# Delta layer's triangular solve: packed 64-row blocks and 32x32 block transposes on the vector engine

## The chip, the cores and the metric

The kernel runs on the eight cores of one Trainium2 chip. Every core runs the same program on its own half of one batch element (256 rows of width 256, of which the core stores 128). The metric is device time in microseconds of the slowest of the eight cores; the median of the runs is what counts.

The engines go by short names. PE is TensorE (its matmuls), DVE is VectorE, ACT is ScalarE, POOL is GpSimd, SP issues the DMAs. Each engine works through its own instruction queue in order, and a wait on a semaphore holds everything queued behind it on that engine.

## What is computed

The network has eight layers (attention and feed-forward in turn). The change lies in the third, a gated delta rule with 32 heads, key size 48 and value size 96:

```python
def step(S, inp):
    qt, kt, vt, gt, bt = inp
    S = S * jnp.exp(gt)[..., None, None]
    mem = jnp.einsum('bhk,bhkv->bhv', kt, S)
    delta = (vt - mem) * bt[..., None]
    S = S + jnp.einsum('bhk,bhv->bhkv', kt, delta)
    o = jnp.einsum('bhk,bhkv->bhv', qt * scale, S)
    return (S, o)
```

The kernel does not step through time. For each head and each block of 128 tokens it forms a strictly triangular 128x128 matrix (AT, the transposed copy), inverts identity minus that matrix, and applies the inverse to the values.

## The kernel before

**Rounds.** The delta layer's 32 heads are taken four at a time (GH = 4), which gives NG = 8 groups; with two token blocks of 128 a group has NV = 8 matrices. `rounds` runs i from -1 to 8 on every engine. In round i three things go side by side: the front work of group i+1 (names a_ and p_: projections, convolution, norms, the matrices AT and PT), the solve of group i (names l_), and the back work of group i-1 (names t_ and o_: values, state, output). Round -1 has only front work, round 0 has no back work, round 7 has no front work, round 8 has only back work.

**The solve.** It doubles block sizes, LEVELS = 2, 4, 8, 16, 32, 64, in six levels numbered 0 to 5. ZT holds the transposed inverse, a full 128x128 tile per matrix in fp32, eight matrices in a row of the buffer. One level, for each half q of the eight matrices, is this chain:

1. PE turns ZT (l_turn, line 1548: four 128x128 transposes per half into PSUM).
2. ACT copies every second block of columns to SBUF as Z (l_z, line 1757).
3. PE multiplies Z by AT (l_x, line 1572), as two 64x64 tiles per matrix at the low levels.
4. ACT copies the product to X (l_x, line 1765).
5. PE multiplies X by ZT (l_y, line 1582).
6. DVE writes the masked result into ZT (l_level, line 1958, a copy under a mask).

Before level 0, POOL resets ZT to the identity (a_reset, line 1857) and DVE writes the first off-diagonal (a_start, line 1948). After level 5, ZT is the stationary operand of t_zv (line 1599) and t_zrest (line 1622).

**Order of the work.** The order on each engine is written out by hand in its `one_round`: each level of the solve is followed or preceded by a fixed piece of front or back work. On PE, between step 3 and step 5 of level 0 stands p_project(i+1, 1) (line 1490); at level 1 t_state (1607) and t_read (1615); at level 2 t_zrest, a_transpose (1499) and t_out (1629); at level 3 a_gate (1515) and a_back (1506); at level 4 a_late (1525 to 1530), o_turn (1636) and a_kk (1537); at level 5 a_kq (1543). After level 5 come o_project(i-1) (1644), which waits until ACT has written yT (o_turn on ACT, line 1782), and p_project(i+2, 0). On DVE the convolution (p_conv, line 1900) stands around levels 0 and 1, t_write0 (1963, 1964) behind level 0, t_rest (1968 to 1970) behind level 1, a_unit (1922) ahead of level 3 and a_gate (1931) behind it, o_gated (1988) ahead of level 4. On ACT, p_tap (line 1719), on whose result the convolution waits, stands behind l_z of level 0. The chain t_zv, t_write0, t_state, t_read, t_rest, t_zrest, t_write1, t_out is one dependency from engine to engine.

**At the start of the layer** POOL clears eleven buffers (line 1877) while DVE works through a chain of 128x64 operations for the gates (`dve_all`, lines 1318 to 1352), and p_project(0, 1) stands on PE behind the two places where PE waits for that chain.

## Time and profile before

| what | value |
| --- | --- |
| median of three runs | 1004.14 us (1001.6 to 1004.51) |
| profiled execution, span of its slowest core (core 4) | 1003.5 us |
| spans of the eight cores | 984.8 to 1003.5 us |
| busy on core 4 | PE 772.1, weight loads 674.3, DVE 595.7, ACT 370.1, POOL 272.9 us |
| the delta layer's head part on core 4 | about 200 to 607 us |
| one full round in it (rounds 1 to 5) | 43.35 us |

A span runs from the first to the last instruction of a core. Times of rows are microseconds from the start of the span of the core that the row belongs to; the lengths in the rows are of one instruction, or of a merged run of like instructions ("x8"). The matmuls' ends are modelled, so a PE that looks full need not be at its best rate.

### The profile page before, as it was taken

Reading aid. Unit: us, or ns where it says so; the run is one execution under the profiler, and the core shown is the slowest. Engines: PE = TensorE matmul, PEld = TensorE weight load, DVE = VectorE, ACT = ScalarE, POOL = GpSimd, SP = SyncE. Lnnn points to the kernel's source line nnn. Section 1 sums busy time; section 2 is a strip of 40 time slices with the busy share of each in tenths; the row PEclk is TensorE's granted clock in tenths of the full one; section 3 lists DMA queues with packets and bytes.
Section 4 is the critical chain, followed back from the end, with each engine's and each line's share of the span. In section 5 each row is a group of like instructions: output and inputs, shape, how many; then the busy total and the mean of one; then the engine's idle time right before and its main releaser. Section 6 shows DMA issues by size and latency. Waiting matters only on the chain. (4 is left out here: it accounts for less than half of the span.)

```text
span 1003.5 us, 17744 instructions; the slowest of 8 cores (984.8 to 1003.5 us)
## 1 busy us (share of the span) xinstructions
PE 772.1 (77%) x7093; PEld 674.3 (67%) x7107; DVE 595.7 (59%) x1238; ACT 370.1 (37%) x848; POOL 272.9 (27%) x182
## 2 busy tenths in 40 slices
PE   4994777446999999999999956445487777589687
PEld 2773577436888898989888845323477777557477
DVE  2434688595566767676675433642588878644243
ACT  1422444214555445554534314301344444213121
POOL 1003266253123031231301004000466666310000
PEclk9755799757799999999999876657699999955579
DMA  1003342211101101010100002101154444100354
GB/s 40 1 1 104 97 131 89 48 41 48 50 2 49 63 12 57 18 49 18 49 18 18 2 16 95 51 27 43 64 173 130 136 127 127 33 13 1 94 194 137
DMA packets 27515, 61.83 MB, mean 62 GB/s; under 512 B 7317, under 2 KB 10250, under 8 KB 27306
## 3 DMA queue, kind: packets, MB, share of 16 engines
q1 hardware_dynamic: 27434, 60.70, 19.4%
q8 instruction: 57, 0.93, 0.4%
q14 instruction: 24, 0.20, 0.1%
HBM read 60.56 MB, written 0.13 MB: 60 GB/s over the span
## 5 line engine op out<-in xcount | busy, mean ns | idle before, releaser
L602 POOL TENSOR_TENSOR m_w_l<-m_w_ffn,m_w_h 128x768 fp32r<-128x768 f32 x65 | 124.1, 1931 | 102.9 <-ACT m_w_h L572 102.7
L258 POOL TENSOR_TENSOR b_rstd<-b_ve,minus_half 128x2 f32<-128x2 f32 (+1 forms) x18 | 12.5, 697 | 286.3 <-DVE b_ve L208 284.5
L1757 ACT COPY dh_Z<-psum 128x256 f32<-128x256 f32 x96 | 35.1, 373 | 115.3 <-PE psum L1548 112.9
L1900 DVE SCALAR_TENSOR_TENSOR dh_conv<-psum,dh_w,dh_conv 128x255 f32<-128x255 f32 (+2 forms) x144 | 60.1, 473 | 27.3 <-ACT dh_conv L1719 26.6
L477 PE MATMUL psum<-m_x_h,m_w_h 128*128 128x256 f32 x300 | 63.6, 295 | 9.5 <-POOL m_w_l L496 6.7
L477 PE MATMUL psum<-m_x_l,m_w_h 128*128 128x256 f32 x300 | 62.6, 291 | 0.0
L477 PE MATMUL psum<-m_x_h,m_w_l 128*128 128x256 f32 x300 | 62.4, 291 | 0.0
L1958 DVE COPY_PREDICATED dh_ZT<-dh_masks,psum 128x256 f32<-128x256 int32 x96 | 43.4, 490 | 26.2 <-PE psum L1582 24.7
L622 DVE TENSOR_TENSOR m5f_h_l<-m5f_hidden,m5f_h_h 128x256 fp32r<-128x256 f32 x50 | 42.6, 852 | 27.1 <-ACT m5f_h_h L589 27.1
L613 DVE TENSOR_TENSOR m5f_silu<-m5f_silu,m_combine_rows 128x256 f32<-128x256 f32 x50 | 56.9, 1138 | 1.4 <-ACT m5f_silu L582 1.4
L553 PE MATMUL psum<-m_w_h,m5f_h_h 128*128 128x256 f32 x100 | 31.6, 316 | 31.8 <-DVE m5f_h_l L622 31.8
L1548 PE MATMUL psum<-ident,dh_ZT 128*128 128x128 f32 x384 | 53.3, 284 | 3.3 <-DVE dh_ZT L1958 3.1
L1572 PEld LDWEIGHTS psum<-dh_Z,dh_AT 64*64 64x64 f32 (+1 forms) x1408 | 46.9, 134 | 10.7 <-ACT dh_Z L1757 8.2
L477 PEld LDWEIGHTS psum<-m_x_h,m_w_h 128*128 128x128 f32 x300 | 49.0, 200 | 7.0 <-issue 6.8
L572 ACT CAST m_w_h<-m_w_ffn 128x768 fp32r<-128x768 f32 x65 | 53.5, 824 | 0.1
L1572 PE MATMUL psum<-dh_Z,dh_AT 64*64 64x32 f32 (+2 forms) x1408 | 52.5, 219 | 0.6
L1582 PE MATMUL psum<-dh_ZT,dh_X 64*64 64x32 f32 (+2 forms) x1408 | 51.8, 218 | 1.2 <-ACT dh_X L1765 1.1
L1582 PEld LDWEIGHTS psum<-dh_ZT,dh_X 64*64 64x64 f32 (+1 forms) x1408 | 46.2, 132 | 8.3 <-issue 3.1
L589 ACT CAST m5f_h_h<-m5f_hidden 128x256 fp32r<-128x256 f32 x50 | 20.3, 406 | 78.1 <-DVE m5f_hidden L618 78.1
L477 PEld LDWEIGHTS psum<-m_x_h,m_w_l 128*128 128x128 f32 x300 | 49.1, 201 | 0.0
L477 PEld LDWEIGHTS psum<-m_x_l,m_w_h 128*128 128x128 f32 x300 | 48.9, 200 | 0.0
L1548 PEld LDWEIGHTS psum<-ident,dh_ZT 128*128 128x128 f32 x384 | 45.0, 147 | 4.9 <-DVE dh_ZT L1958 4.7
(490 smaller groups left out, 1961.5 us busy)
## 6 DMA issues: line engine op xcount, KB each, us to landing
m_w_ffn<-in_ffn SPq DMA_DIRECT2D x100, 384.0 KB, 3.1
dh_w<-in_w_head SPq DMA_DIRECT2D x8, 780.0 KB, 4.3
dh_w_gate<-in_w_gatehead SPq DMA_DIRECT2D x8, 384.0 KB, 5.0
dh_w_out<-in_w_ohead SPq DMA_DIRECT2D x8, 384.0 KB, 3.0
dw_w_ffn<-in_ffn SPq DMA_DIRECT2D x6, 384.0 KB, 5.8
sel_mu<-in_mu SPq DMA_DIRECT2D x1, 1024.0 KB
bias_w_qkv<-in_w_qkv SPq DMA_DIRECT2D x1, 768.0 KB
m1r_select<-in_select SPq DMA_DIRECT2D x1, 600.0 KB, 5.3
```

The lines of the kernel that those rows point to most:

```text
L477: last = pe.matmul(self.gu[:, j % GUS, g, :], a[:, (g * KC + k) * P:(g * KC + k + 1) * P], b[:, k, :], start=n == 0 and k == 0, stop=n == ...
L553: last = pe.matmul(acc[:, n, :], a[:, n * P:(n + 1) * P], b[:, GU:], start=False, stop=False)
L572: act.copy(w_part[j % depth][HI][:], w[:, j % depth, :]).then_inc(w_hi, 1)
L602: pool.tensor_tensor(part[LO][:], w[:, j % depth, :], number(part[HI][:]), ALU.subtract).then_inc(w_lo, 1)
L613: dve.tensor_tensor(s[:, c, :], s[:, c, :], combine_rows[:, j * rows // chunks, :], ALU.mult).then_inc(scaled, 1)
L622: dve.tensor_tensor(h[LO][:, c, :], hidden[:, c, :], number(h[HI][:, c, :]), ALU.subtract).then_inc(h_lo, 1)
L1548: last = pe.transpose(tile_of(L, n, P), ZT[g % 3][:, n, :], core.ident[:])
L1572: last = pe.matmul(halves(q)[od, n % GH, packed_ev], AT[g % 3][ev, n, od], Z[ev, n, packed_ev], start=True, stop=True)
L1582: last = pe.matmul(halves(q)[ev, n % GH, packed_ev], X[od, n, ev], pairs(zt, LEVELS[lv], 1)[:, 0] if ev == od else zt[:, 0], start=True, s ...
L1757: act.copy(packed(Z[:, q * GH:(q + 1) * GH, :], m), pairs(L[:, q, :].rearrange("p (n c) -> p n c", n=GH), m, 0)).then_inc(s["z_ready"], 1)
L1900: last = dve.scalar_tensor_tensor(out, src, tap_of(m, c, TAPS - 1 - back), out, ALU.mult, ALU.add)
L1958: dve.copy_predicated(pairs(ZT[g % 3][:, q * GH:(q + 1) * GH, :], m, 1), packed(mask_of(1 + lv, GH), m), packed(halves(q), m)).then_inc(s[ ...
```

## The change

ZT is no longer turned by PE at each level. A new buffer own_ZT holds only the two 64-row diagonal blocks of each matrix, packed in 64 columns, twice buffered. Z, its block-wise transposed copy, is made by DVE: after each masked copy of levels 0 to 3, and twice after a_start, DVE waits for its own masked copy and transposes 128x256 elements in 32x32 blocks. Up to block size 32 that is the whole transposed copy that the next level needs. PSUM tiles and ACT copies of levels 0 to 4 have half as many columns (`quarters` in place of `halves`). Only for level 5 PE transposes the low 64-row block (l_turn, now once a round, 64x64), and ACT copies it (l_z_top). Level 5's result no longer goes through DVE: ACT copies it to ZT (l_top), after it has put the two diagonal blocks there (l_diag). On ACT both stand at the end of the round, ahead of o_turn. On PE l_turn stands behind a_kk. The first off-diagonal is written by two masked copies of 64 rows each in place of one of 128 rows. ZT, now two buffers in place of three, has to be cleared at the start (two more POOL memsets); X is half as wide; one more constant is loaded.

```diff
-    AT, PT, ZT = three("AT", [P, NV, P]), three("PT", [P, NV, P]), three("ZT", [P, NV, P])
-    Z = sb("Z", [P, NV, P // 2])
-    X = sb("X", [P, NV, P])
+    two = lambda name, shape: [sb(f"{name}{e}", shape) for e in range(2)]
+    AT, PT, ZT = three("AT", [P, NV, P]), three("PT", [P, NV, P]), two("ZT", [P, NV, P])
+    own_ZT, Z = two("own_ZT", [P, NV, HALF]), two("Z", [P, NV, HALF])
+    top_Z = sb("top_Z", [HALF, NV, HALF])
+    X = sb("X", [P, NV, HALF])
...
+        def l_turn(g):
             for q in range(2):
-                pe.wait_ge(s["zt_ready"], level(g, lv, q))
-                l_turn(g, q)
+                pe.wait_ge(s["zt_ready"], lower(g, LAST - 1, q))
+                for n in half(q):
+                    last = pe.transpose(halves(q)[low_rows, n % GH, :], own_ZT[g % 2][low_rows, n, :], core.ident[low_rows, low_rows])
+                last.then_inc(s["zr_ready"], 1)
...
         def one_round(i, l_too, t_too, a_too):
-            if l_too:
-                l_start(i)
...
-                if l_too and lv < NL - 1:
-                    l_next(i, lv)
                 if lv == 2 and a_too:
                     a_transpose(i + 1, 1)
                 if lv == 3 and a_too:
                     a_back(i + 1)
                 if lv == 4 and a_too:
                     a_kk(i + 1)
+                if l_too and lv == LAST - 1:
+                    l_turn(i)
...
-        def l_z(g, lv):
-
-            m = LEVELS[lv]
-            for q in range(2):
-                act.wait_ge(s["zr_ready"], level(g, lv, q))
-                act.copy(packed(Z[:, q * GH:(q + 1) * GH, :], m),
-                         pairs(L[:, q, :].rearrange("p (n c) -> p n c", n=GH), m, 0)).then_inc(s["z_ready"], 1)
-
...
+        def l_z_top(g):
+
+            for q in range(2):
+                act.wait_ge(s["zr_ready"], top(g, q))
+                act.copy(top_Z[:, four(q), :], halves(q)[low_rows]).then_inc(s["topz_ready"], 1)
...
+        def l_diag(g):
+
+            if g < 2:
+                act.wait_ge(s["filled"], FILLED)
+            for rows in (low_rows, high_rows):
+                last = act.copy(ZT[g % 2][rows, :, rows], own_ZT[g % 2][rows])
+            last.then_inc(s["diag_ready"], 1)
+
+        def l_top(g):
+
+            for q in range(2):
+                act.wait_ge(s["y_ready"], level(g, LAST, q))
+                act.copy(ZT[g % 2][low_rows, four(q), high_rows], halves(q)[low_rows]).then_inc(s["top_ready"], 1)
...
+            if l_too:
+                l_diag(i)
+                l_top(i)
             if t_too:
                 o_turn(i - 1)
...
         for buf in (qk[0], qT[0], kT[0], X, state, qk[1], qT[1], kT[1], qk[2], qT[2], kT[2]):
             pool.memset(buf[:], 0.0).then_inc(s["filled"], 1)
+        for buf in ZT:
+            pool.memset(buf[:], 0.0).then_inc(s["filled"], 1)
...
-            odd = lambda ap: ap[:, :, 1:P:2]
-            dve.copy_predicated(odd(ZT[g % 3][:]), mask_of(0, NV), odd(AT[g % 3][:])).then_inc(s["zt0_ready"], 1)
+            for rows in (low_rows, high_rows):
+                last = dve.copy_predicated(own_ZT[g % 2][rows, :, 1:HALF:2], mask_of(0, NV, rows),
+                                           AT[g % 3][rows, :, rows.start + 1:rows.stop:2])
+            last.then_inc(s["zt0_ready"], 1)
+            at("zt0_ready", g)
+            for q in range(2):
+                dve.transpose(Z[g % 2][:, four(q), :], own_ZT[g % 2][:, four(q), :]).then_inc(s["z_ready"], 1)
...
         def l_level(g, lv):
             m = LEVELS[lv]
+            own = own_ZT[g % 2]
             for q in range(2):
                 dve.wait_ge(s["y_ready"], level(g, lv, q))
-                dve.copy_predicated(pairs(ZT[g % 3][:, q * GH:(q + 1) * GH, :], m, 1), packed(mask_of(1 + lv, GH), m),
-                                    packed(halves(q), m)).then_inc(s["zt_ready"], 1)
+                dve.copy_predicated(pairs(own[:, four(q), :], m, 1), packed(mask_of(1 + lv, GH), m),
+                                    packed(quarters(q), m)).then_inc(s["zt_ready"], 1)
+                if lv < LAST - 1:
+                    dve.wait_ge(s["zt_ready"], lower(g, lv, q))
+                    dve.transpose(Z[g % 2][:, four(q), :], own[:, four(q), :]).then_inc(s["z_ready"], 1)
```

## Rows read from the trace of the kernel before

**Rows 1.** The page's first part: busy time, share of the span, instructions, per engine.

```profile
PE 772.1 (77%) x7093; PEld 674.3 (67%) x7107; DVE 595.7 (59%) x1238; ACT 370.1 (37%) x848; POOL 272.9 (27%) x182
```

**Rows 2.** Spans and mean granted TensorE clock of two cores.

```profile
core 3: 1000.9 us, clock 0.837
core 4: 1003.5 us, clock 0.831
```

**Rows 3.** Round 3 by stretches, core 4: length, PE, PEld, DVE, ACT, POOL, granted clock.

```profile
379.00:394.00 15.00, 14.14 (x226) 12.95 (x225) 14.25 (x30) 7.40 (x18) 1.82 (x1) 1.00 0.22 73
...
412.00:419.75 7.75, 7.75 (x63) 7.25 (x63) 5.14 (x10) 1.43 (x4) 0.00 (x0) 1.00 0.12 27
```

**Rows 4.** PE's timeline in round 3: start, length, line, tiles, count, [idle before].

```profile
376.40 1.04 PE L1548 MATMUL psum<-ident,dh_ZT 128*128 128x128 f32 x8
...
391.76 1.10 PE L1622 MATMUL psum<-dh_rest,dh_ZT 128*128 128x96 f32 x8 [0.55 <-DVE dh_rest L1969]
...
413.83 1.14 PE L1582 MATMUL psum<-dh_ZT,dh_X 64*64 64x64 f32 x16
414.90 2.86 PE L1644 MATMUL psum<-dh_w_out,dh_yT 128*128 128x256 f32 x12
...
419.75 1.03 PE L1548 MATMUL psum<-ident,dh_ZT 128*128 128x128 f32 x8
```

**Rows 5.** DVE's timeline in the same round, same columns.

```profile
378.98 2.56 DVE L1900 SCALAR_TENSOR_TENSOR dh_conv<-psum,dh_w,dh_conv 128x255 f32<-128x255 f32 x6 [3.85 <-ACT dh_conv L1719]
381.63 1.31 DVE L1958 COPY_PREDICATED dh_ZT<-dh_masks,psum 128x256 f32<-128x256 int32 x2
...
387.77 0.76 DVE L1958 COPY_PREDICATED dh_ZT<-dh_masks,psum 128x256 f32<-128x256 int32 x2
...
391.06 0.56 DVE L1969 TENSOR_TENSOR dh_rest<-dh_val,dh_rest 128x384 f32<-128x384 f32 x1
...
403.76 2.82 DVE L1988 SCALAR_TENSOR_TENSOR dh_o<-dh_o,dh_oinv,dh_silu_g 128x96 f32<-128x96 f32 x8
```

**Rows 6.** ACT's timeline in the same round, same columns.

```profile
377.03 0.81 ACT L1757 COPY dh_Z<-psum 128x256 f32<-128x256 f32 x2 [6.96 <-PE psum L1548]
...
412.22 1.21 ACT L1782 ACTIVATE dh_yT<-psum,dh_gnorm 128x256 f32<-128x256 f32 x3
```

**Rows 7.** DVE's timeline outside the layer: operations of 128x256 elements.

```profile
181.04 0.42 DVE L618 TENSOR_TENSOR m1f_hidden<-m1f_silu,psum 128x256 f32<-128x256 f32 x1
...
196.41 0.62 DVE L251 TENSOR_SCALAR b_rms_scaled<-normed,b_rstd 128x256 f32<-128x256 f32 x2 [0.34 <-POOL b_rstd L258]
```

**Rows 8.** Timelines at the layer's start: DVE, and POOL's last memset of eleven.

```profile
205.28 8.21 DVE L1324 TENSOR_SCALAR dh_t_v<-dh_t_u 128x64 f32<-128x64 f32 x1 [0.47 <-ACT dh_tab L1298]
...
212.49 0.95 POOL L1877 MEMSET dh_kT<- 128x1024 f32 x1
```

**Rows 9.** First turns of rounds 0 and 1, PE's timeline: core 3, then core 4.

```profile
251.97 1.03 PE L1548 MATMUL psum<-ident,dh_ZT 128*128 128x128 f32 x8
...
287.29 1.03 PE L1548 MATMUL psum<-ident,dh_ZT 128*128 128x128 f32 x8
...
250.22 1.03 PE L1548 MATMUL psum<-ident,dh_ZT 128*128 128x128 f32 x8
...
289.69 1.03 PE L1548 MATMUL psum<-ident,dh_ZT 128*128 128x128 f32 x8
```

**Rows 10.** Core 4 by stretches in round 0 and round 7, columns as in rows 3.

```profile
261.00:271.00 10.00, 10.00 (x100) 8.88 (x99) 4.93 (x10) 3.95 (x9) 1.87 (x1) 0.51 0.36 121
...
568.00:575.00 7.00, 7.00 (x87) 6.14 (x88) 3.12 (x11) 1.91 (x6) 1.30 (x1) 0.53 0.00 0
```

**Rows 11.** Round 7 on core 4, PE's timeline: its first turn and the t_zv behind its solve.

```profile
547.63 1.04 PE L1548 MATMUL psum<-ident,dh_ZT 128*128 128x128 f32 x8
...
577.83 1.10 PE L1599 MATMUL psum<-dh_val,dh_ZT 128*128 128x96 f32 x8 [0.52 <-DVE dh_ZT L1958]
```

More of the change, by code:

```diff
@@ L1226 @@
 NL = len(LEVELS)
+LAST = NL - 1
+HALF = P // 2
 def delta_constants(d):
@@ L1232, in delta_constants @@
     d["ones"] = np.ones((P, P), np.float32)
-    paired = lambda m: (i // m == t // m - 1)[:, (t[0] // m) % 2 == 1]
-    d["level_masks"] = np.stack([paired(m) for m in [1] + LEVELS], 1).astype(np.int32)
+    own = lambda full: full.reshape(2, HALF, 2, HALF // 2)[[0, 1], :, [0, 1], :].reshape(P, HALF // 2)
+    paired = lambda m: own((i // m == t // m - 1)[:, (t[0] // m) % 2 == 1])
+    d["level_masks"] = np.stack([paired(m) for m in [1] + LEVELS[:-1]], 1).astype(np.int32)
+    d["ident_half"] = np.tile(np.eye(HALF, dtype=np.float32), (2, 1))
 class Tables:
@@ L1544, in a_kq, with tiles_of, l_x @@
             last.then_inc(s["kq_ready"], 1)
-        def l_turn(g, q):
-            for n in half(q):
-                last = pe.transpose(tile_of(L, n, P), ZT[g % 3][:, n, :], core.ident[:])
-            last.then_inc(s["zr_ready"], 1)
-        def l_start(g):
-            at("zt0_ready", g)
-            for q in range(2):
-                if g:
-                    pe.wait_ge(s["zt_ready"], level(g - 1, NL - 1, q))
-                l_turn(g, q)
-        def tiles_of(lv):
-            m = LEVELS[lv]
-            if m < 32:
-                return [(slice(r, r + 64), slice(r, r + 64), slice(r // 2, r // 2 + 32)) for r in (0, 64)]
-            return [(slice(r, r + m), slice(r + m, r + 2 * m), slice(r // 2, r // 2 + m)) for r in range(0, P, 2 * m)]
-        def l_x(g, lv):
-            for q in range(2):
-                pe.wait_ge(s["z_ready"], level(g, lv, q))
+        def tiles_of(m):
+            if m < 32:
+                return [(slice(r, r + HALF), slice(r, r + HALF), slice(0, HALF)) for r in (0, HALF)]
+            return [(slice(r, r + m), slice(r + m, r + 2 * m), slice(0, m)) for r in (0, HALF)]
+        def l_x(g, lv):
+            m = LEVELS[lv]
+            for q in range(2):
+                pe.wait_ge(s["z_ready"], lower(g, lv, q))
+                if lv == 0 and g:
+                    pe.wait_ge(s["top_ready"], top(g - 1, q))
                 for n in half(q):
-                    for ev, od, packed_ev in tiles_of(lv):
-                        last = pe.matmul(halves(q)[od, n % GH, packed_ev], AT[g % 3][ev, n, od], Z[ev, n, packed_ev],
+                    for ev, od, _ in tiles_of(m):
+                        last = pe.matmul(quarters(q)[od, n % GH, :], AT[g % 3][ev, n, od], pairs(Z[g % 2][ev, n:n + 1, :], m, 0)[:, 0],
                                          start=True, stop=True)
@@ L1598, in t_zv @@
             for m in range(GH):
-                last = pe.matmul(part(1, m), ZT[g % 3][:, m, :], val[g % 3][:, m, :], start=True, stop=True)
+                last = pe.matmul(part(1, m), ZT[g % 2][:, m, :], val[g % 3][:, m, :], start=True, stop=True)
             last.then_inc(s["zv_ready"], 1)
@@ L1618, in t_zrest @@
         def t_zrest(g):
-            pe.wait_ge(s["zt_ready"], level(g, NL - 1, 1))
+            pe.wait_ge(s["top_ready"], top(g, 1))
             at("rest_ready", g)
             for m in range(GH):
-                last = pe.matmul(part(0, m), ZT[g % 3][:, GH + m, :], rest[:, m, :], start=True, stop=True)
+                last = pe.matmul(part(0, m), ZT[g % 2][:, GH + m, :], rest[:, m, :], start=True, stop=True)
             last.then_inc(s["zrest_ready"], 1)
@@ L1786, in one_round @@
             for lv in range(NL):
-                if l_too:
-                    l_z(i, lv)
+                if l_too and lv == LAST:
+                    l_z_top(i)
                 if a_too:
@@ L1801, in one_round @@
                     t_square(i - 1)
-                if l_too:
+                if l_too and lv < LAST:
                     l_x(i, lv)
+                if l_too and lv == LAST:
+                    l_x_top(i)
                 if lv == 1 and t_too:
@@ L1856, in a_reset @@
         def a_reset(g):
-            pool.tensor_copy(ZT[g % 3][:], core.ident[:].unsqueeze(1).broadcast_to([P, NV, P])).then_inc(s["reset"], 1)
+            if g == 0:
+                pool.wait_ge(s["const_in"], CONSTS)
+            if g >= 2:
+                pool.wait_ge(s["y_ready"], level(g - 2, LAST, 1))
+                at("diag_ready", g - 2)
+            pool.tensor_copy(own_ZT[g % 2][:], ident_half[:].unsqueeze(1).broadcast_to([P, NV, HALF])).then_inc(s["reset"], 1)
         def o_norm(g):
@@ L2017, in one_round @@
                         a_start(i + 1)
-                if l_too:
+                if l_too and lv < LAST:
                     l_level(i, lv)
```

63 lines of the change are left out of this document (44 added, 19 removed).

## Prediction, made before the changed kernel was run

> **What bounds the kernel now.** The page's totals come first: PE is busy 77% of the span, DVE 59% [rows 1]. That is an average over eight layers and says nothing of this stage. The view by cores gives the span that counts, 1003.5 us on core 4; core 3, at 1000.9, is the longest of the cores that I will call undisturbed below [rows 2]. The median of the runs, 1004.14, is 0.6 us above the profiled span, and I add that at the end.
>
> Then the stretches of one full round, round 3 of core 4, 43.35 us from turn to turn (those at 376.40 and 419.75 [rows 4]). The reader should see that two engines are full at once in its first half: from 379 to 394 PE is busy 14.1 of 15 us, and DVE 14.25 of 15 [rows 3]. In the last stretch, 412 to 419.75, PE alone is full and DVE is not [rows 3]. So PE work that is removed is worth its length only where DVE (or ACT) isn't next. That is the question to be put to each half.
>
> **The change, part by part.** I walk through round 3, with its start 376.40 as zero point for both kernels.
>
> *Removed from PE:* six groups of eight turns a round, 1.04 us each [rows 4], so 6.2 us of PE time. *Added to PE:* one group of 64x64 transposes, at half the columns about 0.55 us; bounds 0.35 and 1.07 (that of eight 64x64 products of level 5, 413.83 to 414.90 [rows 4]). I take 0.55. The Trainium skill (TensorEngine Tiling (Array Packing), Feature Incompatibilities) says that column tiling excludes the transpose mode for fp32; by that rule it would be the 1.07 of an ordinary product, and the round 0.5 us longer. No row here shows a 64x64 transpose.
>
> *Added to DVE:* ten block transposes of 128x256 a round. No row shows one. Nearest below: a one-source operation of that size, 0.31 each (0.62 for two); nearest above: the masked copy of level 0, whose destination comes in short runs, 0.73 at most (1.31 for two overlapping, first to last) [rows 5, 7]. I take 0.42 to 0.44, that of a plain two-source operation and of most masked copies of this size [rows 7], plus 0.04 for the wait on its own copy. The masked copies shrink to 128 elements, about 0.30 (0.44 at level 0).
>
> *First half, up to t_zrest.* DVE runs without a gap from the convolution's start at 378.98 to rest's end at 391.62 [rows 5], and t_zrest starts right behind it, at 391.76, after an idle PE [rows 4]. So this run of DVE sets t_zrest, not PE. The changes in it: (a) p_tap, which the convolution waits for, no longer stands on ACT behind the two Z copies (377.03 to 377.84 [rows 6]), which themselves waited for the turn; it can start right at the round's start, so the convolution starts 1.1 us earlier. (b) l_level of level 0 held DVE 1.1 us (1.31 to its last end [rows 5], less the overlap of 0.2 with the operation behind it) and will hold it 1.65: two copies of 0.44 and two transposes, the second copy overlapping the end of the first transpose. Plus 0.55. (c) l_level of level 1 held it 0.7 (0.76 to the last end [rows 5], less 0.1) and will hold it 1.4. Plus 0.7. Sum: 1.1 minus 1.25, so t_zrest starts 0.15 us later than now. Three of the six turns, 3.1 us, lie in this half: PE waits them out, mostly ahead of t_state and of t_zrest, where its idle time should grow from 0.55 to some 2.3 us.
>
> *Second half, to level 5's last product.* Three turns fall, 3.1 us at most. Against that: the transposes of level 3 stand on DVE ahead of o_gated, for which o_turn on PE waits (403.76 to 406.58 [rows 5]), plus 0.7; the new turn stands behind a_kk and its ACT copy is no longer covered by a_kk, plus 0.55 and 0.4. So l_y of level 5 ends 3.1 - 0.7 - 0.55 - 0.4 = 1.45 us earlier than 414.97 [rows 4], at 413.5.
>
> *The end of the round.* This is the place to look at. o_project waits for yT. Now ACT writes yT at 412.22 to 413.43 [rows 6], 1.5 us ahead of o_project at 414.90 [rows 4]. In the changed order o_turn stands on ACT behind l_top, and l_top waits for the last product of level 5. So behind 413.5: a copy of 0.4 (0.81 for two [rows 6]), yT 1.21, two hand-overs of 0.05, and o_project starts at 415.2 instead of 414.9. l_diag (two copies) hides under a_kq. Everything behind o_project is as now. A full round becomes 43.35 + 0.3 = 43.65 us; with rounds 1 to 6 that is plus 1.8 us. With transposes at 0.31 it is minus 0.4 a round, with 0.73 plus 2.2.
>
> *Start of the layer.* One DVE operation of 64 elements takes 8.21 us there; it ends at 213.49, just behind POOL's last memset at 213.44 [rows 8]. So POOL's memsets hold it up, and the whole gate chain, and PE behind that. Two memsets of 0.95 are added and X's is halved: plus 1.4 us on the path. The Trainium skill (GPSIMD Engine Reference, the table of the engine's specifications) states that POOL shares its SBUF interfaces with DVE operations that use two ports or two SBUF inputs; the 8.21 us agree with it. A block transpose that fell under the same rule would wait as well, which is a rival below.
>
> *Round 0* has no back work and loses one turn ahead of the round: minus 0.7 (35.32 us on core 3 now [rows 9]). *Round 7* has no front work, and its solve is a plain chain; 30.2 us from its first turn to t_zv [rows 11]. Each level exchanges a turn and an ACT copy (1.4 us) for a transpose (0.5): five times 0.9, less 1.2 for the added hops of the last level: minus 3.3.
>
> *The clock.* On core 4 round 0 took 39.47 us, on core 3 35.32 [rows 9]. The granted clock was 0.51 on core 4 from 261 to 271 [rows 10], that is the 1.2 GHz level, and it fell after a stretch in which PE did solve products and turns only, with gaps. In round 7 it fell again, to 0.53 from 568 to 575 [rows 10]. The changed round 0 has the same stretch with the turns gone, so I expect the fall on every core: plus 4.15 where it wasn't (39.47 - 35.32). In rounds 1 to 6 the new 2.3 us wait before t_zrest follows small solve products; bounds 0 and 4.15 a round; nearest is a short fall in some of them, since back work surrounds the wait: I take two rounds of six at 2 us, plus 3.9.
>
> Sum on core 3: 1000.9 + 1.8 + 1.4 - 0.7 - 3.3 + 4.15 + 3.9 = 1008.2. Core 4, which has its fall already: 1003.5 + 1.8 + 1.4 - 0.7 - 3.3 + 3.9 = 1006.6. With 0.6 from span to median: 1008.8, say **1009 us**, slower by 0.5%.
>
> **The rivals.**
>
> *Faster: the transposes are short and the clock stays up.* Place: DVE's run in the first half. If a transpose costs 0.31, a round falls by 0.4; if the clock falls in no round: 1000.9 - 2.4 + 1.4 - 0.7 - 3.3 + 0.6 = 996.5. It decides from about 0.40 us a transpose downwards, where DVE's run gets shorter than now. For it speaks that 6.2 us of PE time leave each round; against it, DVE's 14.25 of 15 us [rows 3]. At its far end PE sets the whole round and 5.3 us leave each of eight: 961, to which I give 3%.
>
> *No change: the walk holds, the clock falls in round 0 alone.* 1000.9 + 1.8 + 1.4 - 0.7 - 3.3 + 4.15 + 0.6 = 1004.9.
>
> *Much slower: the transposes wait for POOL,* as the operation of 8.21 us did [rows 8], or cost 0.73. POOL's subtraction for the gate weights falls on level 0's second transpose, that for the weights on level 3's: 1.5 to 2.2 us a round, 1009 + 6 x 2 = 1021.
>
> *The change doesn't do what it says,* say the PE turns stay long: within the terms above; 2%, near 1004.
>
> **How the numbers follow.** Forecast 0.37; no change 0.28; faster 0.24 (0.03 of it the far end); much slower 0.09; doesn't do what it says 0.02. A measurement of this kernel can tell some 0.3% (3 us) from no change, that is 1001.1 to 1007.2. The forecast's own range, 1004 to 1013, lies partly below 1007.2: I count a fifth of it, 0.07, as no change, and 0.04 of the no-change case as slower. Faster 0.24; same 0.24 + 0.07 + 0.02 = 0.33; slower 0.30 + 0.04 + 0.09 = 0.43. The range for 8 in 10 reaches from 996 (most of the faster case) to 1020 (half of the much slower one).
>
> **What would show it.** PE: no 128x128 turns, idle time before t_zrest of 2 us or more, idle time of 1.5 to 1.8 us before o_project that ends with ACT's yT. DVE: full from the convolution to rest, transposes of 0.42 to 0.44. A round of 43.4 to 43.9 us at full clock. The 64-element DVE operation at 9.6 us. A clock near 0.5 in round 0 on all cores. It would be wrong if t_zrest starts more than 1 us earlier in the round, if o_project doesn't wait, or if transposes overlapping POOL's subtractions take over 1 us.

## The result, and the profile after

The changed kernel takes 1033.37 us (median) against 1003.5 before: ratio 1.0277, interval 1.024 to 1.0315, slower by 2.8%. It was forecast slower, by 0.5%; the time lies above the range given (996 to 1020). Executions in which the cores of one die ran longer at a lower granted clock are left out of every time and ratio below.

First the page's totals and the spans of the two cores of [rows 1, 2], in the kernel after.

```profile
PE 770.6 (75%) x6773; PEld 671.7 (65%) x6787; DVE 608.3 (59%) x1310; ACT 352.3 (34%) x800; POOL 271.3 (26%) x184
...
core 3: 1031.1 us, clock 0.796
core 4: 1031.7 us, clock 0.836
```

The totals say nearly nothing: PE's busy time fell by 1.5 us although 6.2 us of turns left each round. Something made the rest of its work longer. The view by stretches, cut at the first masked copy of each round (DVE's line 1999 after, the same copy before), shows where. Columns: stretch, length, busy time of PE, PEld, DVE, ACT and POOL, granted clock, DMA share, GB/s. Core 3, the kernel before, round 3 and round 7 to the end of the heads:

```profile
367.50:410.80 43.30, 42.13 (x594) 38.77 (x594) 30.05 (x67) 21.73 (x49) 11.11 (x7) 1.00 0.13 39
...
540.80:603.80 63.00, 50.45 (x582) 44.37 (x581) 23.91 (x52) 14.72 (x39) 3.27 (x2) 0.84 0.05 14
```

Core 3, the kernel after, rounds 2, 3, 4, 5, and round 7 to the end:

```profile
331.60:383.50 51.90, 48.06 (x554) 44.21 (x553) 31.68 (x77) 19.72 (x43) 10.73 (x7) 0.77 0.09 32
383.50:431.10 47.60, 43.77 (x555) 40.32 (x554) 31.27 (x77) 19.77 (x43) 10.73 (x7) 0.86 0.10 35
431.10:474.60 43.50, 37.49 (x554) 34.28 (x553) 30.96 (x77) 19.49 (x43) 10.72 (x7) 1.00 0.11 38
474.60:526.70 52.10, 48.25 (x555) 44.41 (x554) 31.71 (x77) 19.75 (x43) 10.74 (x7) 0.77 0.10 32
...
570.20:635.30 65.10, 47.87 (x549) 41.64 (x548) 24.30 (x59) 14.81 (x39) 3.27 (x2) 0.79 0.04 13
```

Round 4 kept the full clock: PE has 37.5 us of work instead of 42.1, and the round takes 43.5 us instead of 43.3. So 4.6 us of PE work left and no time came of it. Rounds 2, 3 and 5 fell to a mean granted clock of 0.77 to 0.86 and took 47.6 to 52.1 us. Round 1 fell as well (0.81, 44.8 us); round 6 kept the full clock like round 4. The kernel before has no such round: its rounds 1 to 6 all stand at 1.00, rounds 2 to 6 at 43.3 to 43.4 us. Core 3's difference, 1031.1 - 1000.9 = 30.2 us, by parts:

| part of core 3 | forecast | measured |
|---|---|---|
| up to round 0 (249.7 and 251.4) | +1.4 | +1.7 |
| round 0 (33.7 and 35.4) | -0.7 + 4.15 | +1.7 |
| rounds 1 to 6 (257.4 and 283.4) | +1.8 + 3.9 | +26.0 |
| round 7 to the heads' end (63.0 and 65.1) | -3.3 | +2.1 |
| everything behind | 0 | -1.3 |

How a round falls: two stretches of core 4, the first half of round 4 at the full clock and 23.9 us of round 2, where the clock is down.

```profile
441.50:455.40 13.90, 10.20 (x179) 9.47 (x177) 13.35 (x32) 5.05 (x13) 1.81 (x1) 1.00 0.01 2
...
348.30:372.20 23.90, 23.39 (x197) 22.05 (x198) 14.71 (x33) 5.56 (x14) 4.11 (x2) 0.50 0.14 51
```

In the first, DVE is full (13.35 of 13.9) and PE is not. In the second it is the other way round: PE works at 1.2 GHz (0.50), is busy 23.39 of 23.9 us, and is now itself what the round waits for. PE's timeline on core 4 (columns as in rows 4), round 2 and then round 4:

```profile
346.18 1.12 PE L1571 MATMUL psum<-dh_Z,dh_AT 64*64 64x32 f32 x32
348.81 1.51 PE L1625 MATMUL psum<-dh_write_w,dh_qk 128*48 128x96 f32 x8 [1.52 <-DVE dh_write_w L2024]
350.26 1.92 PE L1581 MATMUL psum<-dh_own_ZT,dh_X 64*64 64x32 f32 x32
...
448.28 0.86 PE L1625 MATMUL psum<-dh_write_w,dh_qk 128*48 128x96 f32 x8 [1.52 <-DVE dh_write_w L2024]
...
455.38 1.10 PE L1640 MATMUL psum<-dh_rest,dh_ZT 128*128 128x96 f32 x8 [2.18 <-DVE dh_rest L2029]
...
471.98 0.63 PE L1589 MATMUL psum<-ident,dh_own_ZT 64*64 64x64 f32 x8
472.84 1.14 PE L1596 MATMUL psum<-dh_top_Z,dh_AT 64*64 64x64 f32 x16 [0.23 <-ACT dh_top_Z L1783]
...
478.72 2.64 PE L1662 MATMUL psum<-dh_w_out,dh_yT 128*128 128x256 f32 x11 [1.68 <-ACT dh_yT L1820]
```

The same t_state before, in round 3 on core 4:

```profile
385.32 0.86 PE L1607 MATMUL psum<-dh_write_w,dh_qk 128*48 128x96 f32 x8 [0.26 <-DVE dh_write_w L1964]
```

A round at the full clock has a wait of 1.52 us ahead of t_state (line 1625), 2.18 ahead of t_zrest (1640) and 1.68 ahead of o_project (1662); before there was 0.26 ahead of t_state, 0.55 ahead of t_zrest [rows 4] and none ahead of o_project. In round 2 the clock fell at 348.3, inside t_state's wait: t_state takes 1.51 us instead of 0.86, the solve's product 1.92 instead of 1.12. On core 3 the falls of rounds 1, 2, 3 and 5 lie between 0.5 us ahead of t_state's start and 2.2 us behind it. Rounds 4 and 6 had the same waits and kept the clock; what decides between rounds is not shown. DVE's timeline on core 4, its operations of both halves and the one at the start of the layer:

```profile
208.29 9.57 DVE L1328 TENSOR_SCALAR dh_t_v<-dh_t_u 128x64 f32<-128x64 f32 x1 [0.47 <-ACT dh_tab L1302]
...
445.58 0.45 DVE L2019 STREAM_TRANSPOSE dh_Z<-dh_own_ZT 128x256 f32<-128x256 f32 x1
445.95 1.22 DVE L1951 SCALAR_TENSOR_TENSOR dh_conv<-psum,dh_w,dh_conv 128x253 f32<-128x253 f32 x3
...
447.67 0.56 DVE L2024 TENSOR_TENSOR dh_write_w<-dh_write,dh_t_h 128x384 f32<-128x384 f32 x1
...
450.73 0.30 DVE L2015 COPY_PREDICATED dh_own_ZT<-dh_masks,psum 128x128 f32<-128x128 int32 x1
...
454.68 0.56 DVE L2029 TENSOR_TENSOR dh_rest<-dh_val,dh_rest 128x384 f32<-128x384 f32 x1
```

### The profile page after: what moved, and what is told of

Its sections match the earlier page's. It is cut to its first block and busy times, and to the rows that moved or that the text cites. A ratio compares the mean times of both kernels' runs of the same rounds, so it can differ in the third digit from the quotient of the medians.

```text
span 1031.7 us, 17151 instructions; the slowest of 8 cores (1009.3 to 1031.7 us)
## 1 busy us (share of the span) xinstructions
PE 770.6 (75%) x6773; PEld 671.7 (65%) x6787; DVE 608.3 (59%) x1310; ACT 352.3 (34%) x800; POOL 271.3 (26%) x184
## 5 line engine op out<-in xcount | busy, mean ns | idle before, releaser
L622 DVE TENSOR_TENSOR m5f_h_l<-m5f_hidden,m5f_h_h 128x256 fp32r<-128x256 f32 x50 | 42.7, 853 | 27.0 <-ACT m5f_h_h L589 27.0
L1897 POOL TENSOR_TENSOR dh_inv<-dh_inv,minus_half 128x16 f32<-128x16 f32 x8 | 23.2, 2904 | 106.8 <-DVE dh_inv L1966 106.8
L1571 PE MATMUL psum<-dh_Z,dh_AT 64*64 64x32 f32 (+1 forms) x1280 | 48.9, 231 | 2.5 <-DVE dh_Z L2019 2.5
L1581 PE MATMUL psum<-dh_own_ZT,dh_X 64*64 64x32 f32 (+1 forms) x1280 | 48.4, 230 | 2.0 <-ACT dh_X L1777 2.0
L1571 PEld LDWEIGHTS psum<-dh_Z,dh_AT 64*64 64x64 f32 (+1 forms) x1280 | 44.0, 147 | 9.0 <-issue 3.9
L1581 PEld LDWEIGHTS psum<-dh_own_ZT,dh_X 64*64 64x64 f32 (+1 forms) x1280 | 43.6, 147 | 9.0 <-issue 4.2
L553 PEld LDWEIGHTS psum<-m_w_h,m5f_h_h 128*128 128x128 f32 x100 | 18.8, 188 | 39.8 <-ACT m5f_h_h L589 29.3
L1882 POOL TENSOR_TENSOR dh_w_l<-dh_w,dh_w_h 128x768 fp32r<-128x768 f32 x16 | 28.9, 1812 | 35.3 <-ACT dh_w_h L1727 35.1
L266 PE MATMUL psum<-ident,normed 128*128 128x128 f32 x22 | 6.3, 436 | 42.4 <-DVE normed L232 42.4
```

The costliest lines, as they stand in the source:

```text
L553: last = pe.matmul(acc[:, n, :], a[:, n * P:(n + 1) * P], b[:, GU:], start=False, stop=False)
L622: dve.tensor_tensor(h[LO][:, c, :], hidden[:, c, :], number(h[HI][:, c, :]), ALU.subtract).then_inc(h_lo, 1)
L1571: last = pe.matmul(quarters(q)[od, n % GH, :], AT[g % 3][ev, n, od], pairs(Z[g % 2][ev, n:n + 1, :], m, 0)[:, 0], start=True, stop=True)
L1581: last = pe.matmul(quarters(q)[ev, n % GH, :], X[od, n, cols], pairs(own_ZT[g % 2][od, n:n + 1, :], m, 1)[:, 0], start=True, stop=True)
L1882: pool.tensor_tensor(w_v[LO][:, k], w_all.rearrange("p (k c) -> p k c", k=KC)[:, k], w_v[HI][:, k].bitcast(F32), ALU.subtract).then_inc(s[ ...
L1897: pool.tensor_tensor(flat(inv[:]), flat(inv[:]), core.minus_half[:, 0:NT * 2 * GH], ALU.pow).then_inc(s["inv_ready"], 1)
```

## The experiments

Theory: PE's new waits, ahead of t_state and of t_zrest, let its clock fall, and the falls are the loss. Rival: DVE's longer chain is the loss and the clock only goes with it. Rounds are given for core 3 unless another is named.

**1. The waits filled** with matmuls that nobody reads, into free PSUM columns (the first filler waits for out_added, the second for p_silu(0), so that their banks are free). Five take 1.38 us, eight 2.05.

```diff
+        def fill(bank, n):
+            for _ in range(n):
+                pe.matmul(bank[:, 3 * P:4 * P], core.ident[:], core.ident[:], start=True, stop=True)
...
                 if lv == 1 and t_too:
+                    if i > 1:
+                        pe.wait_ge(s["out_added"], i - 1)
+                    fill(T[:, 0], 5)
                     t_state(i - 1)
                 if lv == 2 and t_too:
+                    if a_too:
+                        pe.wait_ge(s["act_ready"], 2 * i + 3)
+                        fill(A[:, 0], 8)
                     t_zrest(i - 1)
```

> The changed kernel with idle time of TensorE filled by work that nobody reads: 5 fp32 matmuls 128x128 of the identity ahead of t_state and 8 ahead of t_zrest, each into PSUM columns that nobody uses, where the changed kernel's trace has waits of 1.52 and 2.18 us. Theory (the clock falls because TensorE waits there; the fallen rounds of 47.6 and 51.9 us are the loss): the low-clock stretches of rounds 2, 3 and 5 go, those rounds take 43.5 us as round 4 does, and the time is 1033 - 8.4 - 4.1 - 8.5 = 1012 us, 1009 if round 1 gains as well. Rival (VectorE's longer chain is the loss, and the low clock only accompanies it): rounds as they were, 1033 us, or up to 1040 as 2.8 us of added work a round delay t_state and t_zrest.

> As the kernel with both fillers, but with the 5 matmuls ahead of t_state alone. If the fall follows the first wait (in the fallen rounds the clock drops within a microsecond of t_state's wait of 1.52 us): as with both fillers, about 1012 us. If it follows the wait before t_zrest (2.18 us), or either of the two is enough: rounds still fall, with the stretch beginning some 6 us later in the round, 1025 to 1033 us.

> As the kernel with both fillers, but with the 8 matmuls ahead of t_zrest alone. If the fall follows t_state's wait of 1.52 us: no gain, 1030 to 1035 us. If it follows the wait of 2.18 us before t_zrest, the longer one: rounds 2, 3 and 5 at 43.5 us, about 1012 us. If only the two waits together let the clock fall, this and the filler ahead of t_state alone both give 1012 us.

Both fillers: 1022.86 us, ratio 1.0215 (1.0156 to 1.0275), 10 us less by 3.4 us more work a round. Three of its four executions took 1020 to 1023 us, the fourth 1033.37, so that its interval still touches that of the changed kernel; the rounds tell more. Both rounds of 52 us are gone; rounds 4 to 6 take 44.2 us at a clock of 1.00, rounds 2 and 3 still 47.5 and 45.9, and rounds 1 to 6 together 265.9 instead of 283.4. The last round grew from 65.1 to 69.3. A filler ahead of t_state alone gives 1034.56, ahead of t_zrest alone 1040.84; the latter is slower than the changed kernel, as its filler runs at half clock in the rounds that fell (3.78 us instead of 2.05, round 3 on core 4). A round of the kernel with both (core 3), then PE with the filler ahead of t_state alone (core 4):

```profile
419.00:463.20 44.20, 40.64 (x581) 37.29 (x580) 31.07 (x77) 19.57 (x43) 10.74 (x7) 1.00 0.11 38
```

```profile
391.96 0.86 PE L1625 MATMUL psum<-dh_write_w,dh_qk 128*48 128x96 f32 x8 [0.20 <-DVE dh_write_w L2031]
399.06 2.00 PE L1640 MATMUL psum<-dh_rest,dh_ZT 128*128 128x96 f32 x8 [2.18 <-DVE dh_rest L2036]
```

With t_state's wait down to 0.20 the fall comes at the next wait: t_zrest, behind its 2.18 us, takes 2.00 us instead of 1.10. So the fall follows either wait, and only both fillers together help. The rival, 1033 or more for both fillers, is out for the rounds that fell. The expected 1009 to 1012 was not reached: a round at the full clock became 0.7 us longer, the last round 4.2, and the clock still fell in rounds 2 and 3. In round 2 it fell twice, behind o_project's wait of 1.69 us and where the second filler itself waits for the convolution and then takes 3.60 us instead of 2.05:

```profile
329.86 4.54 PE L1662 MATMUL psum<-dh_w_out,dh_yT 128*128 128x256 f32 x12 [1.69 <-ACT dh_yT L1830]
...
350.57 3.60 PE L1668 MATMUL psum<-ident 128*128 128x128 f32 x16 [1.02 <-DVE dh_conv L1970]
```

**2. The mirror: the kernel before with waits put in.**

```diff
+    scratch = sb("scratch", [P, PARTS3, P])
...
+        eyes = core.ident[:].unsqueeze(1).broadcast_to([P, PARTS3, P])
+
+        def idle(n):
+            for _ in range(n):
+                chain(dve.tensor_tensor(scratch[:], eyes, eyes, ALU.mult))
+
         def t_write0(g):
+            idle(3)
             at("zv_ready", g)
...
         def t_rest(g):
+            idle(3)
             at("ks_ready", g)
```

> The kernel before the change, every part of it, with 3 VectorE multiplications of 128x384 into a buffer that nobody reads ahead of t_write0 and 3 ahead of t_rest, each some 0.55 us, so that TensorE's waits at t_state and t_zrest grow from 0.26 and 0.55 us to about 1.9 and 2.2 us, as in the changed kernel. If such waits are what lets the clock fall, whatever the solve looks like: low-clock stretches of 10 to 24 us in rounds 2 to 6, where this kernel has none, rounds of 47 to 55 us, and 1035 to 1055 us. If the cause is the missing transposes on TensorE, or the smaller matmuls of the solve, and not the waits: no stretch in rounds 2 to 6, rounds of at most 43.35 + 3.3 = 46.7 us, 1020 to 1027 us.

1051.81 us, a single execution. PE's timeline on core 3, then the stretch behind the wait, then DVE's operations put in:

```profile
346.74 1.12 PE L1573 MATMUL psum<-dh_Z,dh_AT 64*64 64x32 f32 x32
350.48 1.51 PE L1608 MATMUL psum<-dh_write_w,dh_qk 128*48 128x96 f32 x8 [2.62 <-DVE dh_write_w L1972]
351.93 1.92 PE L1583 MATMUL psum<-dh_ZT,dh_X 64*64 64x32 f32 x32
```

```profile
350.50:364.20 13.70, 13.70 (x110) 12.67 (x110) 9.93 (x20) 2.60 (x6) 0.00 (x0) 0.50 0.26 88
```

```profile
346.68 2.57 DVE L1966 TENSOR_TENSOR dh_scratch<-ident 128x384 f32<-128x384 f32 x3
...
356.26 1.73 DVE L1966 TENSOR_TENSOR dh_scratch<-ident 128x384 f32<-128x384 f32 x3
```

The clock falls in or within 2 us behind t_state's wait, now in every round from 1 to 6 (48.2 to 51.3 us in rounds 2 to 6), in a kernel with all its PE turns and its old solve, and in this round stays at 1.2 GHz for 13.7 us of work without a gap. A wait of this length is enough, without any other part of the change. At 2.62 us it is longer than the 1.9 intended, and than the 1.52 of the changed kernel, since the first three multiplications took 2.57 us.

**3. Which half of the change made the waits?** DVE's transposes of levels 0 and 1 cut to a 32x32 block each, the rest of them left out, so that the next level multiplies stale blocks; or PE's turns of these levels put back as idle work, with DVE's transposes kept.

```diff
-                    dve.transpose(Z[g % 2][:, four(q), :], own[:, four(q), :]).then_inc(s["z_ready"], 1)
+                    if lv < 2:
+                        dve.transpose(Z[g % 2][0:32, q * GH, 0:32], own[0:32, q * GH, 0:32]).then_inc(s["z_ready"], 1)
+                    else:
+                        dve.transpose(Z[g % 2][:, four(q), :], own[:, four(q), :]).then_inc(s["z_ready"], 1)
```

```diff
+        def l_next(g, lv):
+            for q in range(2):
+                pe.wait_ge(s["zt_ready"], lower(g, lv, q))
+                for n in half(q):
+                    pe.transpose(tile_of(L, n, P), core.ident[:], core.ident[:])
...
+                if l_too and lv < 2:
+                    l_next(i, lv)
```

> The changed kernel with VectorE's transposes of the first two levels cut to one 32x32 block each (the rest of those levels' transposes is left out, so the next level multiplies by stale blocks); nothing else is altered. It takes some 0.35 us of VectorE's queue off each of the two halves of both levels: 0.7 us ahead of t_write0 and another 0.7 ahead of t_rest. If VectorE's new transposes are the whole cause of the two waits: t_state's falls from 1.52 to about 0.3 us and t_zrest's from 2.18 to about 0.6, as before the change, and the clock holds, 1010 us. If the other half is TensorE's, which arrives sooner because 2 x 2.1 us of its transposes are gone: waits of 0.8 and 1.5 us are left, the clock still falls in most rounds, with shorter stretches, 1020 to 1030.

> The changed kernel with TensorE's half of levels 0 and 1 put back as work that nobody reads: behind each of these levels' masked copies 16 fp32 transposes of 128x128 where the kernel before had its l_turn, 2.1 us a level, 4.2 us a round; VectorE's transposes stay. If TensorE's missing transposes are half of the cause (with VectorE's transposes cut small, waits of 1.21 and 1.68 us were left): t_state's wait goes to 0.3 us or less and t_zrest's below 1, the clock holds in rounds 2 to 6, a round takes 43.5 + 4.2 - 3.4 = 44.3 us and the time is 1010 to 1016 us, less although TensorE does more. If VectorE's chain sets the waits whatever TensorE does: both waits stay as the chain moves with the added work, rounds of 46 to 48 us with falls, 1035 to 1050.

PE with DVE's transposes cut small (core 1), then with the turns put back (core 3), and a round of the latter:

```profile
349.12 0.86 PE L1625 MATMUL psum<-dh_write_w,dh_qk 128*48 128x96 f32 x8 [1.21 <-DVE dh_write_w L2027]
355.72 1.99 PE L1640 MATMUL psum<-dh_rest,dh_ZT 128*128 128x96 f32 x8 [1.68 <-DVE dh_rest L2032]
```

```profile
392.52 0.86 PE L1625 MATMUL psum<-dh_write_w,dh_qk 128*48 128x96 f32 x8 [0.65 <-DVE dh_write_w L2032]
...
399.62 1.10 PE L1640 MATMUL psum<-dh_rest,dh_ZT 128*128 128x96 f32 x8 [1.30 <-DVE dh_rest L2037]
...
422.97 4.54 PE L1662 MATMUL psum<-dh_w_out,dh_yT 128*128 128x256 f32 x12 [1.69 <-ACT dh_yT L1828]
```

```profile
375.10:418.70 43.60, 39.33 (x571) 35.99 (x570) 31.01 (x77) 19.58 (x44) 10.74 (x7) 1.00 0.11 38
```

With the small transposes (still 0.20 us each, so only 0.5 us left each level) waits of 1.21 and 1.68 us remain and the rounds fall as before, 47.3 and 51.7 us on core 1: 1041.31 us, a single execution, more than either case expected. With the turns put back, eight a level that take 1.04 us together, 2.1 us a round (the expectation counted double), the waits are 0.65 and 1.30 us, a round at the full clock is as long as without them, 43.5 us, and only short stretches at half clock are left (rounds of 45.2 us). Those of the rounds of 45.2 us begin at the third new wait: behind its 1.69 us o_project takes 4.54 us instead of 2.86. The time is 1014.48 us, ratio 1.0105 (1.0074 to 1.0137): 19 us less with more work on PE. Both halves made the waits of t_state and t_zrest: DVE's queue is longer, and PE, without its turns, is early.

**4. The end of the round.** ACT's o_turn ahead of l_diag and l_top, alone and with both fillers.

```diff
+            if t_too:
+                o_turn(i - 1)
             if l_too:
                 l_diag(i)
                 l_top(i)
-            if t_too:
-                o_turn(i - 1)
```

> The changed kernel with ScalarE's o_turn moved ahead of l_diag and l_top, so that o_project no longer waits 1.68 us at the end of a round. If that wait lies on the round's path at the full clock: a round at the full clock falls from 43.5 to about 42.0 us, and with the clock falling as often as before the time is 1033 - 7 x 1.5 = 1023 us. If the wait at the end of the round is also what lets the clock fall: no low-clock stretch in rounds 2 to 6, and about 1002 us. If t_zrest's and t_state's waits merely grow by what o_project gains: rounds stay at 43.5 us and the time at 1033.

> Both fillers (5 and 8 matmuls) and ScalarE's o_turn moved ahead of l_diag and l_top. With the fillers alone the fallen rounds went from 47.6 and 51.9 to 44.2 us, with single stretches of 3.4 us left, of which some came late in a round, near o_project's wait of 1.69 us. If that wait is what is left for the clock to fall in: no low-clock stretch in rounds 2 to 6, rounds of 42.5 to 43 us, and 1021 - 6 x 1.4 - 5 = 1007 us. If what is left comes from the matmuls waiting themselves (the filler ahead of t_zrest waits 1.03 us for the convolution): rounds with a stretch stay at 45 us and the time at 1015 to 1020.

Alone: 1016.47 and 1021.77 us, two executions, too few for an interval, but near the 1023 of the first case. The profiled one still has a low stretch in every round of 2 to 6 (44.2 to 48.9 us). With both fillers: 1005.3 us, ratio 0.9994 (0.9977 to 1.0011), level with the kernel before. Round 3 of it on core 3:

```profile
371.20:413.70 42.50, 40.65 (x581) 37.36 (x581) 31.10 (x77) 19.42 (x43) 10.73 (x7) 1.00 0.12 39
```

One stretch of 3.4 us is left in rounds 1 to 6, and a round takes 42.4 us instead of 44.2 with the fillers alone: o_project's wait of 1.7 us was a loss of every round, as long as the clock holds.

**5. The order, in place of the fillers, and then everything.** t_write0 ahead of p_conv(0, 3), t_rest ahead of p_silu(0) and p_conv(1, 3), t_write1 ahead of p_silu(1), and on ACT each p_tanh behind l_x of its level:

```diff
-                if a_too:
-                    if lv == 0:
-                        p_conv(i + 1, 0, 3)
                 if t_too:
                     if lv == 0 and i < NG:
...
                 if a_too:
                     if lv == 0:
+                        p_conv(i + 1, 0, 3)
+                if lv == 1 and t_too:
+                    t_rest(i - 1)
+                if a_too:
+                    if lv == 0:
                         p_conv(i + 1, 1, 1)
                     if lv == 1:
+                        p_silu(i + 1, 0)
                         p_conv(i + 1, 1, 3)
-                        p_silu(i + 1, 0)
```

> No filler: the changed kernel with VectorE's and ScalarE's order altered in the first half of a round, so that what TensorE waits for comes first. On VectorE t_write0 goes ahead of p_conv(0, 3), t_rest ahead of p_silu(0) and p_conv(1, 3), which change places, and t_write1 ahead of p_silu(1); on ScalarE each p_tanh goes behind the l_x copies of its level. No instruction is added or taken away. If VectorE's queue ahead of t_write0 (1.15 us of convolution) and of t_rest (1.2 + 0.95 us) is the cause of both waits: t_state's wait falls from 1.52 to about 0.4 us and t_zrest's from 2.18 to below 1, a round takes about 41 us, the clock stays up as with the fillers, and the time is 1033 - 21 - 6 x 2.5 = 997 us, faster than before the change. If the waits only move to a_transpose or l_y, which then come late: rounds of 43.5 us with as many falls, 1028 to 1035 us.

> The altered order and ScalarE's o_turn ahead of l_diag and l_top. If the two save separate waits: another 1.4 us a round below the altered order alone, some 988 us. If with all of TensorE's longer waits gone the clock also holds in rounds 0 and 7: 980 us. If the end of the round is set by something else than o_project's wait: the same time as with the altered order alone.

> The altered order of VectorE and ScalarE, o_turn ahead of l_diag and l_top, and fillers of 5 matmuls ahead of t_state and 4 ahead of t_zrest (these now wait for p_conv(0, 3) instead of p_silu(0)). With the order and the tail alone a wait of 1.21 us was left ahead of t_state, and every fall began there. If that wait is all that is left for the clock to fall in: no low-clock stretch in rounds 2 to 6, rounds of 40.5 to 41.5 us against 42.43 with the fillers and the tail in the old order, and 1005 - 7 x 1.4 = 995 us, faster than before the change. If the order only moves work and the round is set by something else (VectorE's sum): rounds of 42.4 us, 1005. If falls remain: 1012 to 1018.

The order alone: 1039.89 us, ratio 1.0338, no gain on the changed kernel. t_zrest's wait falls from 2.18 to 0.47 us, but 1.21 us stay ahead of t_state, and the falls begin in or behind it; a round at the full clock takes 43.7 us, so the 1.1 us by which t_zrest starts earlier are given back behind it, where a_back now waits 0.73 us for DVE. With the tail 1018.13, with tail and fillers 1003.09, ratio 0.9989 (0.9977 to 1.0002); the expectations, 988 and 995, were not reached. Its rounds take 41.9 us but for one of 45.0. PE there on core 3, and the stretch that follows:

```profile
400.35 1.08 PE L1518 MATMUL psum<-ident,dh_qk 128*112 128x128 f32 x8 [0.73 <-DVE dh_qk L1981]
...
402.55 0.52 PE L1537 MATMUL psum<-dh_late,identb 128*128 128x512 bf16 x1 [0.40 <-DVE dh_silu_g L1990]
```

```profile
402.70:409.50 6.80, 6.80 (x66) 6.10 (x65) 2.22 (x10) 2.88 (x5) 1.97 (x2) 0.50 0.01 2
```

The last fall again follows waits, of 0.73 and 0.40 us. They were filled as well, and those of the last round:

```diff
+                if lv == 4 and a_too and t_too:
+                    fill(T[:, 0], 2)
                 if lv == 4 and a_too:
                     a_late(i + 1)
...
+                if lv == 3 and a_too and t_too:
+                    pe.wait_ge(s["o_sb"], i)
+                    fill(T[:, 0], 5)
                 if lv == 3 and a_too:
                     a_back(i + 1)
```

> The kernel with the altered order, the tail and the two fillers (1003 us), with fillers also where its trace has waits left: 5 matmuls ahead of a_back (0.73 us) and 2 ahead of a_late (0.40), behind which the one remaining fall of 6.8 us in rounds 2 to 6 begins; and in the last two turns 4 ahead of l_x of level 3, 8 ahead of o_turn, 11 ahead of the last t_zv, 4, 9, 5, 46 and 8 ahead of t_read, t_zrest, t_out, o_turn and o_project. If the waits are what the clock follows: no stretch in rounds 1 to 6 (3.1 us back), most of the stretches of 13.7 and 17.1 us of the last round gone, which takes 62 instead of 66 us, and 996 us, faster than before the change. If the last round's length is that of its chain on VectorE and ScalarE, whatever the clock: 1000. If the fillers delay what stands behind them: 1003 or more.

> The kernel before the change with the same fillers of its last two turns alone. If they help there as much: 1000 to 1002 us, and what they give is no merit of the change. If the clock falls there for other reasons: 1004.

> The kernel before the change with the same altered order of VectorE and ScalarE. There TensorE's waits at t_state and t_zrest are only 0.26 and 0.55 us, so that the order can give at most 0.8 us a round: 43.35 to 42.6 us, 1004 - 7 x 0.8 = 998 us. If the order costs elsewhere what it gives (o_project, a_transpose): 1004. If it lets the clock fall: above 1010.

1001.05 us, ratio 0.997 (0.9951 to 0.9989): faster than before the change, by 0.3%. A full round and the last on core 3:

```profile
368.40:410.70 42.30, 41.57 (x587) 38.20 (x587) 31.81 (x77) 19.63 (x43) 10.66 (x7) 1.00 0.12 39
...
537.30:602.80 65.50, 63.37 (x760) 59.59 (x759) 24.38 (x59) 14.96 (x39) 3.27 (x2) 0.97 0.05 14
```

Rounds 1 to 6 hold 1.00 throughout. The last round hardly gets shorter although its clock is 0.97 (66.1 us without these fillers, at 0.77): that speaks for its chain as what sets its length, the second case, though the fillers may also have delayed it. On the kernel before, the fillers of the last round cost 0.2% (1005.97, ratio 1.0022, 1.0006 to 1.0038), and the altered order gives nothing (1004.63, ratio 1.0004), as its rounds stay at 43.3 us, of which PE works 42.2. The kernel before with fillers in its full rounds was not tried; it has neither l_diag nor l_top, and so no tail to move.

**6. The memsets** moved from the start of the layer to POOL's work ahead of round 0.

```diff
-        for buf in ZT:
-            pool.memset(buf[:], 0.0).then_inc(s["filled"], 1)
...
             if i + 2 < NG:
                 p_rest(i + 2)
+            if i < 0:
+                for buf in ZT:
+                    pool.memset(buf[:], 0.0).then_inc(s["filled"], 1)
```

> The changed kernel with the two memsets of ZT moved from the start of the layer to GpSimd's work ahead of round 0, behind p_rest(1), where nothing waits for them. If VectorE's operation at the start of the layer waits for the whole row of memsets: it lasts about 7.7 us instead of 9.57 (the two memsets took 1.84 us each in that run; before the change, with 11 memsets, it lasted 8.21), and the layer's rounds start 1.4 to 1.9 us sooner; rounds 1 to 7 as in the changed kernel, 1031 us. If the operation's length has nothing to do with the memsets: 9.57 us as it was, 1033.

1031.96 us, a single execution, which does not tell it from the changed kernel (1031.69 to 1034.43). DVE's operation on core 1:

```profile
206.20 7.78 DVE L1328 TENSOR_SCALAR dh_t_v<-dh_t_u 128x64 f32<-128x64 f32 x1 [0.47 <-ACT dh_tab L1302]
```

It lasts 1.8 us less, the length of the two memsets (1.84 us together; the expectation gives that as the length of each). Rounds 2 and 3 take 51.9 and 47.6 us as in the changed kernel.

## Why the prediction was wrong, point by point

- *The clock of rounds 1 to 6* is the step that failed: "nearest is a short fall in some of them, since back work surrounds the wait: I take two rounds of six at 2 us, plus 3.9". On core 3, three of rounds 2 to 6 fell, by 8.4, 4.1 and 8.6 us against round 4, and round 1 lost some 5 (44.8 us; 39.9 with the fillers, at 1.00). That is 26 instead of 3.9. The cause was named rightly, PE's waits; three things about it were not. The price per round was bounded at 4.15 us by round 0's fall [rows 9, 10], where the clock came back after 10 us; in a full round it stays down up to 23.9 us, PE becomes what the round waits for, and two rounds lost twice that bound. The back work around the wait did not protect: the fall in round 2 came at t_state, with work before and behind. And the prediction looked at t_zrest's 2.3 us only, while t_state's 1.52 us was enough in four rounds. By its own upper bound, 4.15 a round, rounds 1 to 6 would have cost 25 and the sum 1030; the range, with 1020 at its end, left that bound out. That the bound of six rounds comes near the 26 measured is chance: four rounds fell, two of them by twice the price. None of the signs that the prediction named for being wrong came (t_zrest early, o_project without a wait, transposes over 1 us); it named none for the clock of these rounds.
- *A full round at the full clock*: 43.65 forecast, 43.5 measured. Its parts held: transposes of 0.45 (0.42 to 0.44 taken, plus the wait), masked copies of 0.26 to 0.30, 2.18 us idle ahead of t_zrest (2.3), 1.68 ahead of o_project (1.5 to 1.8), 13.9 us from the convolution's start to t_zrest against 12.8 before, so 1.1 later where 1.25 was forecast. What o_project's wait costs is shown by its removal, 1.7 us a round with the clock up.
- *The new turn*: 0.63 us for eight, near the 0.55 taken. The rule cited from the Trainium skill (TensorEngine Tiling (Array Packing), Feature Incompatibilities) would have made it 1.07; this did not come, as eight 64x64 products stand as 16 instructions of 1.14 us together and the eight transposes as 8. Whether these transposes run under column tiling at all no run shows.
- *The memsets*: 9.57 us (9.6 forecast), and 7.78 with them moved. The Trainium skill (GPSIMD Engine Reference, Specifications) says that POOL shares its SBUF interfaces with DVE operations of two SBUF inputs; the multiplications put into the kernel before agree, three of which took 2.57 us where POOL's subtraction ran beside the first (to 347.65) and 1.73 without one. DVE's new transposes are not held up so: that at 445.58 lasts 0.45 us beside the subtraction below, as those elsewhere do. The rival "much slower by POOL" did not come; the time passed its 1021 by another way.

```profile
445.70 1.81 POOL L1887 TENSOR_TENSOR dh_wg_l<-dh_w_gate,dh_wg_h 128x768 fp32r<-128x768 f32 x1 [11.51 <-ACT dh_wg_h L1733]
```

- *Round 0*: the fall came on every core, as forecast (a clock of 0.74 to 0.85 from 252 to 285 us; before, 1.00 on all but core 4), but the round grew by 1.7 us, not 3.45. What its two terms are singly stays open, as no run shows this round at the full clock.
- *Round 7*: -3.3 forecast, +2.1 measured. On core 4 its solve, from the first product (577.07) to t_zv (605.38), takes 28.3 us against 30.2 from the first turn [rows 11], so 1.9 were gained there, with the clock down from 594. What the step had not counted: from its first masked copy to that first product 7.1 us pass, where 4.3 passed to the first turn, with o_project's wait among them; and behind t_zv's start the end takes 1.2 us more, where o_project runs at half clock (4.72 us; 2.78 before).

```profile
577.07 1.12 PE L1571 MATMUL psum<-dh_Z,dh_AT 64*64 64x32 f32 x32
...
605.38 2.00 PE L1617 MATMUL psum<-dh_val,dh_ZT 128*128 128x96 f32 x8 [2.13 <-ACT dh_yT L1820]
607.17 4.72 PE L1662 MATMUL psum<-dh_w_out,dh_yT 128*128 128x256 f32 x12
```

- *The faster rival* needed transposes of 0.40 us or less and a clock that holds; its far end, 961, needed PE to set the round. Most transposes took 0.45, and at the full clock PE does not set the round: its 4.6 us came back as waits.

## What to carry to other kernels

Work taken from an engine where another one sets the time, as DVE did here, gives waits, not time; and on TensorE the waits have a price of their own, since the clock can fall in them and everything behind runs at half rate. So list for a change which waits on TensorE it makes or lengthens, look in the trace at what a fall costs in a stage where TensorE is nearly full, and take the upper end of that price into the range. Where such a wait can't be removed by order, idle matmuls in it can be worth more than they cost: here order, tail and fillers took the changed kernel from 2.8% slower to 0.3% faster.

## What the runs showed of the hardware that was not expected

The granted clock fell in or behind waits of 1.0 to 2.6 us (1.02 and 1.69 with the fillers, 1.21 with the order, 1.52 in the changed kernel, 2.18 with t_state's filler alone, 2.62 in the mirror), in one case behind 0.73 and 0.40 close together, and then stayed at 1.2 GHz for up to 23.9 us in which PE was busy 23.39 us. Not every such wait led to a fall: rounds 4 and 6 of the changed kernel kept the clock. The Trainium skill (TensorE: Matmul & The Clock Gate, Part 1) has the clock at 1.2 GHz after idle time and at 2.4 GHz after sustained work; the two levels agree, the return after sustained work came here much later than the work began. A kernel with more work on TensorE was faster three times: by 10 us with the fillers, by 19 with the turns put back, and by 15 with fillers added to order and tail (1018.13 to 1003.09). And the cores of one run can settle in different patterns with the same program: with the small transposes core 1 alternated between rounds of 47.3 and 51.7 us, while core 2 of the same execution took 42.7 to 44.4 from round 3 on.
